# Edge layer of a graph network: halving the products of both layers by accumulating SBUF-to-SBUF transfers

**Trace summary.** How to read it: one execution, slowest core, us unless ns; L and a number is a source line. 1 busy time by engine, 2 the same in 40 slices (tenths; PEclk the granted TensorE clock), 3 DMA queues, 4 the chain that set the end, 5 groups by cost and what they waited for, 6 DMA issues and landing times. The chain is left out here.

```text
span 6708.7 us, 133851 instructions
## 1 busy us (share of the span) xinstructions
PE 4690.1 (70%) x29696; PEld 3741.5 (56%) x29696; DVE 5507.2 (82%) x13211; ACT 2436.3 (36%) x7406; POOL 4951.1 (74%) x4374
## 2 busy tenths in 40 slices
PE   3243443434333348888888888988888889898987
PEld 2122222222222237777777777777777777777775
DVE  3456666565555679999999999999999999999997
ACT  1000000000000025555555555555555555555553
POOL 4777777777777057777777777777777777777773
PEclk9866666666666679999999999999999999999997
DMA  4222222222222042222222222222222222222221
GB/s 105 43 60 62 59 62 60 59 63 59 59 58 55 11 117 63 60 63 65 60 60 65 63 60 60 66 61 60 61 66 61 60 62 65 60 60 60 66 62 32
DMA packets 569306, 411.99 MB, mean 61 GB/s; under 512 B 376984, under 2 KB 520088, under 8 KB 566904
## 3 DMA queue, kind: packets, MB, share of 16 engines
q1 hardware_dynamic: 462376, 350.91, 19.5%
q0 software_dynamic: 106496, 57.29, 6.6%
HBM read 313.61 MB, written 94.20 MB: 61 GB/s over the span
## 5 line engine op out<-in xcount | busy, mean ns | idle before, releaser
L968 POOL DMA_INDIRECT source<-table,idx_b x1664 | 1607.3, 966 | 659.5 <-issue 416.9
L450 POOL DMA_INDIRECT rows<-table,idx_c x1664 | 1608.7, 967 | 572.9 <-issue 506.8
L975 POOL TENSOR_TENSOR prod<-prod 128x1536 f32<-128x1536 f32 x416 | 1439.2, 3460 | 446.4 <-DVE prod L1297 446.4
L1037 PE MATMUL p_w<-w_part,hid 96*128 96x512 bf16 (+1 forms) x3328 | 1016.3, 367 | 475.8 <-DVE prod L1297 415.8
L1059 PE MATMUL p_suma<-prod,ident 128*128 128x192 f32 x6656 | 1326.9, 351 | 2.3 <-POOL prod L975 2.3
L1059 PEld LDWEIGHTS p_suma<-prod,ident 128*128 128x128 f32 x6656 | 1204.4, 207 | 100.7 <-issue 68.8
L1074 PE MATMUL p_sumb<-prodb,ident 128*128 128x192 f32 x6656 | 1199.4, 329 | 0.8 <-DVE prodb L1275 0.8
L520 PE MATMUL win<-hot,rows 128*35 128x128 f32 x3328 | 650.7, 375 | 758.6 <-DVE hot L756 740.6
L1074 PEld LDWEIGHTS p_sumb<-prodb,ident 128*128 128x128 f32 x6656 | 1131.4, 192 | 68.9 <-DVE prodb L1275 1.1
L520 PEld LDWEIGHTS win<-hot,rows 128*35 128x35 f32 x3328 | 500.9, 159 | 976.5 <-issue 621.9
L768 DVE TENSOR_TENSOR acc<-acc,win 35x128 f32 x1664 | 465.5, 280 | 468.2 <-issue 252.5
(11 more groups left out here) (172 smaller groups left out, 5116.0 us busy)
## 6 DMA issues: line engine op xcount, KB each, us to landing
dst_row<-local_d SPq DMA_DIRECT2D x208, 512.0 KB
hid<-hid_d SPq DMA_DIRECT2D x208, 384.0 KB
hid_d<-high SPq DMA_DIRECT2D x312, 128.0 KB
nodes<-parts_d SPq DMA_DIRECT2D x1664, 24.0 KB
rows<-table,idx_c POOLq DMA_INDIRECT x1664, 2.5
hid_d<-middle SPq DMA_DIRECT2D x208, 128.0 KB
source<-table,idx_b POOLq DMA_INDIRECT x1664
hid_d<-low SPq DMA_DIRECT2D x104, 128.0 KB
```

The source lines that it names most:

```text
L450: pool.indirect_dma_start(rows[:, s, t], None, table, bass.IndirectOffsetOnAxis(ap=idx_c[:, s, t:t + 1], axis=0)).then_inc(rows_landed[s][ ...
L968: pool.indirect_dma_start(source[:, b, t], None, table1, bass.IndirectOffsetOnAxis(ap=idx_b[:, b, t:t + 1], axis=0)).then_inc(source_lande ...
L975: pool.tensor_tensor(prod[:, h, :, 0:8, :], prod[:, h, :, 0:8, :], prod[:, h, :, 8:16, :], ALU.add).then_inc(halved_a, 1)
L1037: pe.matmul(p_w[t // 2 % 2][:, t % 2, 0:cols.stop - cols.start], hid[:, (b - net) % RING, t // HT, net, t % HT * P:(t % HT + 1) * P], w_pa ...
```

**Old kernel.**

- time, median of 3 runs: 6712.95 us
- the profiled execution's own time: 6710.61 us
- its span: 6708.7 us
- VectorE (DVE) busy: 5507.2 us, 82%
- GpSimd (POOL) busy: 4951.1 us, 74%
- TensorE matmul (PE) busy: 4690.1 us, 70%
- ScalarE (ACT) busy: 2436.3 us, 36%
- GpSimd's addition in prod (L975): 416 times, 3460 ns mean, 1439.2 us
- TensorE's sum of prodb (L1074): 6656 matmuls, 1199.4 us

**Reference program.**

```python
# per edge: s1 = 16 scalars, v1 = 16 vectors, sh1 = sqrt(3) * direction
w = _mlp(emb, fc1_w1, fc1_w2)                     # 512 weights of the edge
Wss, Wvv, Wsv, Wvs = ...                          # four of E x 16 x 8
vdot1 = einsum('euk,ek->eu', v1, sh1) / SQRT3
s_t = a1 * (einsum('eu,euw->ew', s1, Wss) + einsum('eu,euw->ew', vdot1, Wvv))
v_t = a1 * (einsum('eu,euw->ew', s1, Wsv)[:, :, None] * sh1[:, None, :] + einsum('euk,euw->ewk', v1, Wvs))
w2 = _mlp(emb, fc2_w1, fc2_w2)                    # 384 weights, six of E x 8 x 8
# second layer: the same kind of products, summed over u = 0..7, gives scal, gates, vecs
edge_out = concatenate([tanh(scal), (vecs * tanh(gates)[:, :, None]).reshape(E, 24)], axis=1) * norm[:, None]
out = segment_sum(edge_out, edge_dst, num_segments=num_nodes)
```

**Patch.** The addition of the upper half of prod into its lower half becomes a transfer from SBUF to SBUF that adds to what it finds (`accum_op`), issued by GpSimd, one for each half of 4 tiles. A like pair of transfers is new for prodb, after VectorE's join: 8 terms become 4, and TensorE sums 4 in place of 8. The semaphores for them are one for each half. In GpSimd's order the transfer of prodb's half 0 stands at the end of a block's turn, that of half 1 at the start of the next turn.

```diff
-        halved_a, joined_b = sem("halved_a"), sem("joined_b")
+        halved_a, joined_b = [sem("halved_a0"), sem("halved_a1")], sem("joined_b")
+        halved_b = [sem("halved_b0"), sem("halved_b1")]
...
             def halve_a(i, lo, h):
                 pool.wait_ge(w_used, a_tiles(i, lo) + (h + 1) * HT)
-                pool.tensor_tensor(prod[:, h, :, 0:8, :], prod[:, h, :, 0:8, :], prod[:, h, :, 8:16, :], ALU.add
-                                   ).then_inc(halved_a, 1)
+                pool.nop(nofuse=True)
+                pool.dma_start(prod[:, h, :, 0:8, :].rearrange("p t u o -> p t (u o)"),
+                               prod[:, h, :, 8:16, :].rearrange("p t u o -> p t (u o)"),
+                               accum_op=ALU.add).then_inc(halved_a[h], 16)
+
+            def halve_b(i, h):
+
+                pool.wait_ge(joined_b, 2 * i + h + 1)
+                pool.nop(nofuse=True)
+                pool.dma_start(prodb[:, h, :, 0:4, :].rearrange("p t u o -> p t (u o)"),
+                               prodb[:, h, :, 4:8, :].rearrange("p t u o -> p t (u o)"),
+                               accum_op=ALU.add).then_inc(halved_b[h], 16)
 
             def body(k, b, lo):
...
+                if has(lo, 2):
+                    halve_b(i - 2, 1)
                 if has(lo, 0):
                     halve_a(i, lo, 0)
...
                 if has(lo, -2):
                     gather(kn, bn, i + 2, ahead, range(1, T))
+                if has(lo, 1):
+                    halve_b(i - 1, 0)
...
-                        pe.wait_ge(halved_a, 2 * i + h + 1)
+                        pe.wait_ge(halved_a[h], 16 * (i + 1))
...
-                        pe.wait_ge(joined_b, 2 * i - 3 + h)
+                        pe.wait_ge(halved_b[h], 16 * (i - 1))
...
-                                       start=(u == 0), stop=(u == 7))
-                    if us[-1] == 7:
+                                       start=(u == 0), stop=(u == 3))
+                    if us[-1] == 3:
                         mm.then_inc(sumb_mm, 1)
...
                 weights(2, 3, net=0)
-                sum_b(0, range(0, 5))
+                sum_b(0, range(0, 2))
                 weights(4, 5, net=0)
-                sum_b(0, range(5, 8))
-                sum_b(1, range(0, 2))
+                sum_b(0, range(2, 4))
+                sum_b(1, range(0, 1))
                 weights(6, 7, net=0)
-                sum_b(1, range(2, 8))
+                sum_b(1, range(1, 4))
```

**Predicted.** VectorE was taken to bound the edge layer, busy 1942 of 2000 us. Lateness of 6 to 9 us less some 3 us slack gave likeliest 3.6 us a block, 208 x 3.6 = 750 us more: 7460 us, range 6850 to 8500.

**After the run.** Slower: a run takes 16.4% more time than it did.

| | before | after |
|---|---|---|
| time, median | 6712.34 us | 7815.51 us (7813.87 to 7818.44, 4 runs) |
| ratio | 1 | 1.164, 95% interval 1.1625 to 1.1654 |
| span of the profiled execution | 6708.7 us | 7812.0 us |
| VectorE busy in all | 5507.2 us | 5035.8 us |
| GpSimd busy in all | 4951.1 us | 4740.3 us |

The change made the kernel 1103 us slower, although VectorE, which bounded it, was busy for 471 us less. The stretch from 4500 to 6500 us lies in the edge layer in both traces. After the change it holds 78 blocks and not 98: 25.6 us a block in place of 20.4.

A forecast was written before the change was run, and what follows sets the result against it.

The forecast's parts named there:

- The direction and the mechanism: Edge layer: prodb's half 0 transfer stands behind seven gathers in GpSimd's order, TensorE waits in order; slower, chance 0.81.
- 6 to 9 us late: TensorE's sum of prodb in each edge-layer block, ahead of the weights of tiles 4 and 5 that VectorE needs.
- The issue: GpSimd issues the transfer for prodb's half 0 by about 5007.6 to 5010.6, where the join ended at 5002.66.
- The landing: Transfers of 524 KB take 2.2 us at 240 GB/s, with some 2 us to complete; prodb's lands at 5012 to 5015.
- the adding reads: Transfers of 786 KB and 524 KB, 3.3 and 2.2 us, would take longer if the reads for adding count as well.
- The sum: Edge layer: 3 to 6 us a block more, at the likeliest 3.6, over 208 blocks 750 us.
- some 3 us of slack: Part of the 6 to 9 us by which TensorE is late that was expected not to delay VectorE.
- VectorE's relief: Products of msg and the second vt_r speed up without GpSimd's two additions: 1.85 + 1.39 = 3.24 us a block.

**Why the prediction was right, and which of its terms were mis-sized.**

- **The main cause.** The change put a new transfer into a chain that TensorE walks in order. In a block, VectorE finishes a half of the second layer's products (its last step there is a joining addition, the join), GpSimd works off seven gathers before it issues the transfer that halves them, the transfer lands, and only then does TensorE sum them and make the next weights for VectorE. From join to sum it took 12.4 us on average after the change, 6.2 to the issue and 6.2 from there, and 3.3 us before. TensorE stood 7.8 us a block waiting for that transfer, and VectorE 7.3 us a block waiting for weights. The second layer's transfers alone, with the first layer's addition left on GpSimd, made the kernel 8048.9 us (before: 6712.9), with the DMA engines busy to a share of only 0.47. The first layer's transfers alone made it 6715.9 us, as before. Issuing the second layer's transfers between the gathers brought the whole change from 7815.5 to 7110.7 us.

- **The direction and the mechanism were right.** The prediction read GpSimd's order against the timeline: the join done early, the last gather late, the sum waiting in between. It had the sum 6 to 9 us late. It is 9.1 us late on average (12.4 less 3.3), and 7.9 us in the block shown at 5031.64 us. The issue lay inside its forecast, 4.9 to 7.9 us after the join: 5.2 and 7.3 us in turn.

- **The landing was mis-sized.** The step was: 2.2 us for 524 KB at 240 GB/s and some 2 us to complete, so 4.2 us. The median landing is 6.3 us. The rate came from the plain traffic before, and adding transfers do not move at it: after the change 545 MB of them took 3627 us of all engines (52.1% of 7812.0 us less 443 us for gathers), 150 GB/s. As plain copies, with the reordered issue, the same bytes moved at 346 GB/s. The prediction had named the adding reads as a possible surcharge and left them out of the sum.

- **The sum was 3.6 us a block at the likeliest; it is 5.2.** VectorE's busy time falls by 2.3 us a block (19.8 to 17.5) and its idle time rises by 7.5 (0.6 to 8.1); 5.23 us times 208 blocks is 1088 of the 1103 us measured. The prediction's sum was 6 to 9 us of lateness less some 3 us of slack. In the trace before, the slack is the time from the end of the weights of tiles 4 and 5 to VectorE's first product with them. The one block that the prediction read had 3.9 us of it:

```profile
5007.90 0.60 PE L1037 MATMUL p_w<-w_part,hid 96*128 96x512 bf16 x2
...
5012.36 0.68 DVE L1290 TENSOR_TENSOR prod<-p_w,s 128x512 f32<-128x512 f32 x1
```

- Over 97 blocks this slack is 2.1 us on average and 1.2 us in many. So lateness came out at the upper end and slack too small, and 9.1 - 2.1 + 0.3 us (TensorE's clock, below) give VectorE's wait of 7.3 us a block. Against it stand the 2.3 us that VectorE gains, which the prediction priced but did not take off: that its likeliest value came as near as it did is in part the luck of misses on both sides.

- **TensorE's clock was not in the sum.** In one block after the change it had waited 7.59 us for the transfer, and in the stretch that follows, from 5031.60 to 5033.90 us, the granted clock is 0.50 (third number from the end of the line), the lower of its two levels (1.2 and 2.4 GHz). Before the change the same work, from 5006.00 to 5010.50 us, ran at a granted clock of 1.00:

```profile
5031.60:5033.90 2.30, 2.26 (x6) 1.76 (x7) 0.00 (x0) 0.00 (x0) 0.00 (x0) 0.50 1.19 171
```

```profile
5006.00:5010.50 4.50, 4.12 (x25) 3.53 (x22) 1.90 (x6) 1.33 (x5) 2.47 (x3) 1.00 0.48 124
```

- Four passes of the sum now take 1.64 us, where ten took 1.79, and the two weight products 1.06 us, where they took 0.60. That is (1.64 - 0.72) + (1.06 - 0.60) = 1.4 us more, between the landing and VectorE's next product, than the same passes would take at the full clock; that only four passes and not ten stand there takes 1.1 us off again, so the two leave 0.3 us. The Trainium skill, "TensorE: Matmul & The Clock Gate", section "What's actually happening", says that the slow state is the default and activity lifts it; the two windows agree.

- **VectorE's relief was right in kind and too large in size.** 3.24 us a block were priced, for two products that looked held up by GpSimd's additions. The second vt_r gave its 1.39 us (1739 to 349 ns), msg only 1.03 (2203 to 1172 ns): in some blocks it now runs beside GpSimd's smaller products. In the block at 5014.69 us it took 1.97 us beside them, in the next block 0.35 us. The long times go with running at the same moment as GpSimd's work, not with the additions being on GpSimd as such: with the second layer's transfers alone the additions were on GpSimd as before, and msg, beside one of them, still took 2.22 us, while the second vt_r, beside none, took 0.35:

```profile
5015.45 0.35 DVE L1337 TENSOR_TENSOR vt_r<-vt,vec_s 128x192 f32<-128x192 f32 x1
...
5018.39 3.44 POOL L976 TENSOR_TENSOR prod<-prod 128x1536 f32<-128x1536 f32 x1 [5.81 <-DVE prod L1310]
...
5019.82 2.22 DVE L1376 TENSOR_TENSOR msg<-cv,vec_s 128x192 f32<-128x192 f32 x1
```

- The Trainium skill, "SBUF — State Buffer", section "Who interferes with whom", says that a VectorE instruction with two SBUF inputs contends with a GpSimd instruction that reads SBUF. These three lines agree with it; why msg was quick beside GpSimd's smaller products in the block after 5014.69 us was not tried and stays open.

- **Could any order have paid?** Not with these transfers, as far as was tried, which is one other order. With it the issue comes 0.9 us after the join, but the transfers run among each other, the DMA share is 0.98, and the way from issue to sum takes 7.6 us on average in place of 6.2. The kernel stayed 5.8% slower than before. Taking the data down to a quarter in that order gave 6593.9 us, and copying in place of adding 6743.2 us (both leave terms out of the sums), so the rest of the loss hangs on how much the transfers move and on their adding. The way from join to sum fell with the block in both: by 2.3 us with short rows (block 2.4 us) and by 1.2 us with copies (block 1.7 us). Whether it fell because the DMA engines were no longer at their limit or because each transfer lands sooner stays open, since both shrink together in those two runs. The first layer's half shows a like trade: with its transfers alone VectorE's 1.8 us a block came through, and waits for the transfer's landing took them back.

**What to carry to other kernels.**

Moving an addition from an engine to an adding transfer frees the engine and lengthens the way from producer to consumer: 3.5 us on GpSimd became 7.4 us from issue to landing here. So first look up how late the consumer can take it, and what stands ahead of the issue in the issuing engine's order. Where the consumer is an engine that works in order and also feeds the bounding engine, lateness beyond the slack comes through: here 9.1 us of lateness became 7.3 us of waiting, and TensorE began again at the lower clock. Read the slack over many blocks, for one block can have twice the usual. Take off what the change gives back, too. And price an adding transfer by an adding transfer, not by the plain traffic in the trace.

**What the runs showed of the hardware.**

- Adding transfers of 512 rows made 528 packets each, plain copies of the same rows 168 on average. Shortening the rows to a quarter left the 528 packets and cut the time of all engines only from 3627 to 1665 us (28.3% of 7448.8 us less 443 us), so at these row lengths the price does not go by the bytes alone. Whether it goes by the number of rows was not tried: all these transfers had 512.
- GpSimd's issue of one such transfer took 1.4 to 1.7 us with adding, 0.8 us without. The product that follows was slower behind adding transfers than behind plain ones: the one for wg took 869 ns after the change and 319 ns with plain copies (411 before). That the issue causes it is not shown.
- The Trainium skill, "DMA: Bandwidth & Descriptors", section "Anatomy of one DMA — SWDGE (gpsimd) path", gives a fit of 2.0 us and bytes over 436 GB/s; an estimate by it is 3.8 us for 786 KB. The plain copy's 4.0 us agree; the adding transfer's 7.0 to 7.4 us do not, and the measurement decides. The smaller plain copies of the same kernel, of 524 KB, do not agree either: their sum began 6.7 us after their issue on average, and TensorE was waiting for them.
